# Rotary embedding of a two-layer-block kernel on 8 cores: the partition swap read from PSUM on VectorE in place of a permutation matmul

**Profile.** The page is one execution under the profiler, slowest core; times in us unless marked ns, Lnnn a source line. Parts: engine busy times, 40 slices in busy tenths (PEclk is TensorE's granted clock), DMA queues, the critical chain, the costliest instruction groups (busy, mean ns, idle before and its releaser), DMA issues.

```text
span 3584.3 us, 55321 instructions; the slowest of 8 cores (3561.1 to 3584.3 us)
## 1 busy us (share of the span) xinstructions
PE 3351.7 (94%) x18357; PEld 1778.9 (50%) x18708; DVE 2445.3 (68%) x5447; ACT 1206.6 (34%) x1888; POOL 120.2 (3%) x106
## 2 busy tenths in 40 slices
PE   6999988898888899879999999999999999999996
PEld 2776755565555555434444444444444444444442
DVE  1443459888888776548666666666677777766667
ACT  1111139999999766525100000000011111100103
POOL 0000000000000111110000000000000000000000
PEclk9999989999999999999999999999999999999998
DMA  9623214345555855569211111131122222211114
GB/s 166 117 52 73 54 39 70 65 71 76 64 80 72 140 117 106 118 181 316 68 39 39 39 39 39 42 104 61 62 83 97 86 97 86 74 51 38 62 37 167
DMA packets 267780, 303.50 MB, mean 85 GB/s; under 512 B 180208, under 2 KB 190576, under 8 KB 257648
## 3 DMA queue, kind: packets, MB, share of 16 engines
q1 hardware_dynamic: 259632, 262.19, 29.7%
q0 software_dynamic: 7872, 37.75, 6.6%
HBM read 238.16 MB, written 71.43 MB: 86 GB/s over the span
## 4 chain that ended last, share of the span: by engine, by line
PE 80%; issue 6%; DMA 5%; DVE 5%; ACT 3%; SPq 0%; DVEq 0%; POOL 0%; ACTq 0%; another core or an unknown queue 0%; POOLq 0%
PE ps L559 34%; PE ps L574 16%; PE ps L398 6%; PE ps L429 5%; PE ps L495 4%; PE ps L455 4%; PE ps L393 3%; PE ps L387 3%; PE ps L471 2%; DMA rd<-rr 2%; DVE Sbig L825 2%; ACT PTs L659 1%; DMA xw<-xres_in 1%; PE ps L498 1%; DMA wk<-wk_in 1%
## 5 line engine op out<-in xcount | busy, mean ns | idle before, releaser
L559 PE MATMUL ps<-x2T,dec 128*128 128x512 bf16 x5519 | 1212.2, 379 | 16.9 <-ACT x2T L680 8.2
L559 PEld LDWEIGHTS ps<-x2T,dec 128*128 128x128 bf16 x5632 | 551.3, 98 | 677.0 <-issue 14.4
L574 PE MATMUL ps<-dec,hT 128*128 128x512 bf16 x2603 | 573.6, 379 | 11.9 <-DVE hT L1009 3.2
L825 DVE TENSOR_SCALAR_CACHE_REDUCE Sbig<-ps 128x1024 f32<-128x1024 f32 (+3 forms) x464 | 500.3, 1106 | 61.5 <-PE ps L429 24.1
L574 PEld LDWEIGHTS ps<-dec,hT 128*128 128x128 bf16 x2656 | 259.3, 98 | 326.2 <-issue 18.3
L733 ACT ACTIVATE sil<-ps 128x512 f32<-128x512 f32 x176 | 95.7, 594 | 966.6 <-PE ps L559 959.7
L429 PE MATMUL ps<-K,Qt 128*128 128x512 bf16 (+2 forms) x1180 | 358.8, 366 | 37.6 <-DVE Sbig L825 22.4
L495 PE MATMUL ps<-PTs,V 128*128 128x384 bf16 (+3 forms) x1190 | 343.5, 348 | 51.3 <-ACT Oraw L648 26.7
L881 DVE TENSOR_SCALAR dec<-X 128x512 uint16<-128x512 uint16 x792 | 183.4, 288 | 275.6 <-PE ps L574 173.9
L893 DVE TENSOR_TENSOR dec<-dec,X 128x2048 bf16<-128x2048 f16 x264 | 323.5, 1225 | 28.6 <-DVE dec L891 1.4
L891 DVE TENSOR_TENSOR dec<-dec,sgn 128x2048 uint16<-128x2048 uint16 x264 | 323.5, 1225 | 28.4 <-DVE sgn L887 0.9
(11 more groups left out here) (105 smaller groups left out, 2903.2 us busy)
## 6 DMA issues: line engine op xcount, KB each, us to landing
X<-units_in SPq DMA_DIRECT2D x264, 256.0 KB, 2.6
Rsb<-rd SPq DMA_DIRECT2D x64, 256.0 KB, 7.0
xs<-x_in POOLq DMA_DIRECT2D x7, 2048.0 KB, 18.5
x2d<-r SPq DMA_DIRECT2D x12, 1024.0 KB, 6.3
wq<-wq_in POOLq DMA_DIRECT2D x4, 2048.0 KB, 83.4
qd<-Qst SPq DMA_DIRECT2D x64, 128.0 KB, 1.9
Qt<-qd SPq DMA_DIRECT2D x16, 512.0 KB, 8.7
ond<-Ost SPq DMA_DIRECT2D x16, 512.0 KB, 8.8
```

Of the source, the lines that this page charges most:

```text
L559: ins = te.matmul(bank(4 * (m % 2) + 2 * up + half), wt[:, n, 128 * b:128 * b + 128], x2T[:, 4 * n + b, 512 * half:512 * half + 512], star ...
L574: ins = te.matmul(bank(tt), hT[:, 11 * n + b, 128 * tt:128 * tt + 128], wt[:, n, :], start=(b == 0 and n == 0), stop=(b == 10 and n == 3))
L825: v.tensor_scalar(S_row(s)[:, 1024 * e:1024 * e + wid], sbuf2(n)[:, :wid], -SCALE, None, ALU.mult, ALU.min, accum_out=mm[:, s % 4, e:e + 1 ...
```

**Starting point.**

| what | value |
|---|---|
| span of the profiled execution, its own time | 3584.3 us, 3586.21 us |
| spans of the 8 cores | 3561.1 to 3584.3 us |
| PE, DVE, ACT busy over the span | 94%, 68%, 34% |
| PE share of the chain that ended last | 80% |
| DVE busy in the five windows of 80 us from 80 to 480 us | 29.85 to 37.81 us |
| PE waits for wk transfers at the start | 28.7 us in 4 waits, the only PE wait above 1.0 us before 499 us |
| rotary on DVE per K or Q job | three instructions of 128x512 f32, 692, 690 and 692 ns |
| granted clock from 505 to 530 us | 0.50; DVE busy 4.37 to 4.52 us of each 5 us there |

**Task.**

```python
q = (x @ Wq.T).reshape(b, s, H, DH)      # s 4096, D 2048, H 16, KVH 4, DH 128
k = (x @ Wk.T).reshape(b, s, KVH, DH)
v = (x @ Wv.T).reshape(b, s, KVH, DH)
q = q * cos + _rotate_half(q) * sin      # rotate_half: concatenate([-t[half:], t[:half]])
k = k * cos + _rotate_half(k) * sin
...
scores = einsum('bhqd,bhkd->bhqk', q, k) * DH ** -0.5
scores = where(iq >= ik - 128, scores, -inf)
out = einsum('bhqk,bhkd->bhqd', softmax(scores), v) @ Wo.T
x = layernorm(x + out)
...
h = silu(x @ w_gate.T) * (x @ w_up.T)    # weights dequantised from 4 bits, inner size 5632
y = h @ w_down.T
x = layernorm(x + y / rms(y))
```

**Change tried.** The permutation matrix, its transfer, the 96 permutation matmuls and ScalarE's 96 copies that fed them are removed. VectorE now reads the other 64 partitions of the job's own PSUM bank: two multiplies by sin, of 64 partitions each, whose source partitions lie 64 away from those written, then the multiply by cos of the whole bank into an SBUF tile, then the add of the two SBUF tiles. That is four instructions for three. Jobs take eight banks in turn instead of four, and a bank is free after the multiply by cos (vC) rather than after the add (vR).

```diff
@@ -47,6 +47,12 @@
     ROPE_RANK.append(_n)
     _n += _j[0] != "V"
 NROPE = _n
+V_RANK = []
+_n = 0
+for _j in JOBS:
+    V_RANK.append(_n)
+    _n += _j[0] == "V"
+NVJ = _n
 JOB_END = {}
 for _n, _j in enumerate(JOBS):
     JOB_END[(_j[0], _j[1])] = _n + 1
...
@@ -173,7 +178,7 @@
     xs = [sb(f"xs{b}", 160 + 16 * b, [128, 16, 512], BF16) for b in range(2)]
     tab = [sb(f"tab{b}", 192 + 4 * b, [128, 2, 512], F32) for b in range(2)]
     t1 = sb("t1", 200, [128, 512], F32)
-    qtmp = [sb(f"qtmp{b}", 202 + b, [128, 512], BF16) for b in range(2)]
+    t2 = sb("t2", 202, [128, 512], F32)
     Qst = [sb(f"Qst{b}", 204 + b, [128, 2, 2, 128], BF16) for b in range(2)]
 
     Sbig = [sb(f"Sbig{b}", 64 + 16 * b, [128, 4096], F32) for b in range(2)]
...
@@ -356,29 +360,21 @@
 
         @blk.tensor
         def _(te):
-            te.wait_ge(dCon, 32)
-
-            def swap(j):
-                q = ROPE_RANK[j]
-                te.wait_ge(aA, j + 1)
-                if q >= 2:
-                    te.wait_ge(vR, q - 1)
-                te.matmul(bank(4 + q % 2), pswap[:], qtmp[q % 2][:],
-                          start=True, stop=True).then_inc(tSw, 1)
+            te.wait_ge(dCon, 16)
 
             for j, (kind, sp, x) in enumerate(JOBS):
-                out = bank(j % 4)
+                out = bank(j % 8)
                 if kind == "K" and sp >= 1 and x == 0:
                     te.wait_ge(dX[sp % 2], 16 * ((sp + 1) // 2))
                 if kind == "V" and sp == 0 and x == 0:
                     te.wait_ge(dWv, 16)
                 if kind == "Q" and sp == 0 and x % 2 == 0:
                     te.wait_ge(dWq[x // 2], 16)
-                if j >= 4:
-                    if JOBS[j - 4][0] == "V":
-                        te.wait_ge(aA, j - 3)
+                if j >= 8:
+                    if JOBS[j - 8][0] == "V":
+                        te.wait_ge(aA, V_RANK[j - 8] + 1)
                     else:
-                        te.wait_ge(vR, ROPE_RANK[j - 4] + 1)
+                        te.wait_ge(vC, ROPE_RANK[j - 8] + 1)
                 if kind == "K":
                     for c in range(16):
                         if sp == 0 and x == 0 and c % 4 == 0:
...
@@ -400,12 +396,8 @@
                                             own_blocks(xs[sp % 2][:, c, :]),
                                             start=(c == 0), stop=(c == 15))
                 ins.then_inc(tJ, 1)
-                if j >= 1 and JOBS[j - 1][0] != "V":
-                    swap(j - 1)
-            swap(NJ - 1)
-
-
-            te.wait_ge(aA, NJ)
+
+            te.wait_ge(aA, NVJ)
             te.wait_ge(vR, NROPE)
             for s in range(NROW + 9):
                 for kind, e in PLAN[s]:
...
@@ -591,14 +583,9 @@
         @blk.scalar
         def _(sc):
             for j, (kind, sp, x) in enumerate(JOBS):
-                q = ROPE_RANK[j]
-                sc.wait_ge(tJ, j + 1)
                 if kind == "V":
-                    sc.activation(Vs[sp][:, x, :], bank(j % 4), AF.Copy).then_inc(aA, 1)
-                else:
-                    if q >= 2:
-                        sc.wait_ge(tSw, q - 1)
-                    sc.activation(qtmp[q % 2][:], bank(j % 4), AF.Copy).then_inc(aA, 1)
+                    sc.wait_ge(tJ, j + 1)
+                    sc.activation(Vs[sp][:, x, :], bank(j % 8), AF.Copy).then_inc(aA, 1)
 
             def exp_piece(s, x):
                 u, hh = divmod(s, 4)
...
@@ -775,27 +762,28 @@
                 if x == 0:
                     v.wait_ge(dTab[sp % 2], 16 * (sp // 2 + 1))
                 cos, sin = tab[sp % 2][:, 0, :], tab[sp % 2][:, 1, :]
-                src, swp = bank(j % 4), bank(4 + q % 2)
+                src = bank(j % 8)
                 if kind == "Q":
                     cos = own_blocks(cos).unsqueeze(1).broadcast_to([128, 2, 2, 128])
                     sin = own_blocks(sin).unsqueeze(1).broadcast_to([128, 2, 2, 128])
                     src = src.rearrange("p (h t q) -> p h t q", h=2, t=2)
-                    swp = swp.rearrange("p (h t q) -> p h t q", h=2, t=2)
                     tmp = t1[:].rearrange("p (h t q) -> p h t q", h=2, t=2)
+                    own = t2[:].rearrange("p (h t q) -> p h t q", h=2, t=2)
                     n = 8 * sp + x
                     dst = Qst[n % 2][:]
                 else:
-                    tmp = t1[:]
+                    tmp, own = t1[:], t2[:]
                     dst = Ks[sp][:, x, :]
-                v.wait_ge(tSw, q + 1)
+                v.wait_ge(tJ, j + 1)
                 if q >= 1:
                     v.wait_ge(vR, q)
-                v.tensor_tensor(tmp, swp, sin, ALU.mult)
-                v.tensor_tensor(src, src, cos, ALU.mult).then_inc(vC, 1)
+                v.tensor_tensor(tmp[0:64], src[64:128], sin[0:64], ALU.mult)
+                v.tensor_tensor(tmp[64:128], src[0:64], sin[64:128], ALU.mult)
+                v.tensor_tensor(own, src, cos, ALU.mult).then_inc(vC, 1)
                 v.wait_ge(vC, q + 1)
                 if kind == "Q" and n >= 2:
                     v.wait_ge(dQs[n % 2], 16 * (n // 2))
-                v.tensor_tensor(dst, src, tmp, ALU.add).then_inc(vR, 1)
+                v.tensor_tensor(dst, own, tmp, ALU.add).then_inc(vR, 1)
 
 
             v.wait_ge(tJ, NJ)
...
@@ -1090,7 +1078,6 @@
         @blk.sync
         def _(sy):
             sy.dma_start(out=ident[:], in_=ident_in[:, :]).then_inc(dCon, 16)
-            sy.dma_start(out=pswap[:], in_=pswap_in[:, :]).then_inc(dCon, 16)
             for sp in range(2):
                 sy.dma_start(out=tab[sp][:], in_=tab_in[sp]).then_inc(dTab[sp], 16)
 
```

More of the change, by code:

```diff
@@ L150, in build_program @@
     identf_in = inp("identf_in", [128, 128], F32)
-    pswap_in = inp("pswap_in", [128, 128], BF16)
     units_in = inp("units_in", [132, 128, 1024], U16)
@@ L222, in build_program @@
     ident = sb("ident", 206, [128, 128], BF16)
-    pswap = sb("pswap", 206.25, [128, 128], BF16)
     identf = sb("identf", 169, [128, 128], F32)
@@ L258, in build_program @@
     dQs = [sem("dQsA"), sem("dQsB")]
-    tJ, tSw, aA, vC, vR = sem("tJ"), sem("tSw"), sem("aA"), sem("vC"), sem("vR")
+    tJ, aA, vC, vR = sem("tJ"), sem("aA"), sem("vC"), sem("vR")
     dQt = [sem("dQtA"), sem("dQtB")]
@@ L1364 @@
     units = units.reshape(132, 128, 1024)
-    pswap_np = np.zeros((128, 128), dtype=BF)
-    for a in range(128):
-        pswap_np[(a + 64) % 128, a] = 1.0
     ident_np = np.eye(128, dtype=np.float32).astype(BF)
@@ L1391 @@
             "xres_in": np.ascontiguousarray(own[:, :, pi_d]),
-            "ident_in": ident_np, "identf_in": np.eye(128, dtype=np.float32), "pswap_in": pswap_np, "units_in": units,
+            "ident_in": ident_np, "identf_in": np.eye(128, dtype=np.float32), "units_in": units,
         })
```

**Estimate beforehand.** The prediction took TensorE's own work to bound the projection stage. From 3591.3 us it took 20 us for the permutation matmuls and 2 us for the hand-over to attention, giving 3569 us, with a range of 3561 to 3579 us.

**Outcome.** New time over old: 0.9932, so faster.

The changed kernel is faster by 0.7%: the ratio of its time to that of the kernel before is 0.9932 (95% interval 0.9911 to 0.9952). On the 3591.3 us before that is 3567 us. The ratio leaves out executions in which one half of the chip ran at a lower clock; medians over all executions were 3578.51 us (11) and 3594.66 us (10). The profiled execution took 3566.26 us, and its cores span 3551.0 to 3564.9 us (before 3561.1 to 3584.3 us).

The account below looks back on a forecast made before the run.

Parts of the forecast that it names:

- 20 us for the permutation matmuls: Projection stage: each permutation matmul takes 0.21 us of TensorE's 3.71 us Q job pitch; removing it from 96 jobs saves 20 us.
- a shorter wait before attention: From last projection job to attention's first matmul: one rotary chain left instead of two, 5.1 to about 3.1 us, saving 2 us.
- ScalarE's copies give nothing: Projection stage: TensorE sets the pace, so removing ScalarE's copies saves nothing by itself.
- VectorE's fourth instruction fits: Projection stage: half-partition multiplies cost as much as whole ones, so the chain of about 2.9 us fits the 3.50 us pitch.
- the stretch at half clock behind the hand-over: Behind 503 us, where VectorE carries the work at half clock: nothing changes.
- 1 or 2 us lost to the weight transfers at the start: Start of the kernel: the weight transfers might take back 1 or 2 us of the gain.
- the eight banks give nothing by themselves: Projection stage: only TensorE's own work is on the path, so eight banks save nothing by themselves.
- the slow case: Projection stage: shifted multiplies at half speed, 1.38 us each, chain 4.3 us, over the pitch; kernel ends at about 3624 us.

**Why the prediction was right.**

The forecast was 3569 us (3561 to 3579), and the ratio puts the changed kernel at 3567 us. The sum was 20 us for the permutation matmuls and 2 us for a shorter wait before attention. Both terms are found in the traces, the second a little smaller; two steps beside the sum were off.

**The main cause.** In the projection stage TensorE is the full engine (80.00 of 80 us busy after, 79.53 before), and 96 permutation matmuls were taken from its stream. Each was worth 0.21 us: the pitch of the Q jobs went from 3.71 to 3.50 us. With 96 plain matmuls of that size put back on a version whose jobs take four banks in turn, without any copy on ScalarE, the kernel went from 0.9926 to 0.9994 of the time before. Attention, which starts at 481.7 us in the changed kernel, then started at 501.6 and 502.2 us on the two cores where TensorE waited for no bank, and at 504.5 us in the median, with 1.3 to 2.9 us of such waits on the other six. With 288 of them no core waited for a bank, and attention started 61.9 us later than in the changed kernel, 0.215 us each. The Trainium skill, page "TensorE: Matmul & The Clock Gate", section "Step-by-step: what each phase is for", says that a matmul streams one moving column per cycle; the estimate by it is 512 / 2.4 GHz = 0.213 us, and these runs agree at a granted clock of 1.00.

**ScalarE's copies give nothing.** The prediction said so. The run with one matmul per job put back had no copies and was no faster than the kernel before (0.9994, 0.9978 to 1.0010).

**The hand-over to attention.** This is the time from the end of the last projection job to attention's first matmul. The prediction took 2 us from it, from 5.1 to 3.1 us. Measured on the slowest cores: 5.06 us before and 3.38 us after, 1.7 us less. The chain of four instructions takes 2.95 us, and 0.43 us pass before and behind it. This term is read from the traces; no run changed it alone. Before, two rotary chains were still to be run after the last job, because each permutation matmul stood behind the next job's matmuls; after, one is, since nothing stands between a job and its chain.

**VectorE's fourth instruction fits.** The prediction took 2.9 us for the chain against a pitch of 3.50 us. Measured: 2.95 us, and 0.53 us idle in each pitch. The step it rests on, that a multiply of 64 partitions with its source 64 partitions away costs as much as a whole one, holds: 693 and 684 ns against 692 ns.

**Behind the hand-over and at the start.** The prediction left the stretch at half clock behind the hand-over as it was. TensorE's granted clock is 0.50 there for about 25 us in both kernels, and VectorE is busy 4.37 to 4.52 us of each 5 us before and 4.37 to 4.42 us after. The prediction allowed 1 or 2 us lost to the weight transfers at the start; TensorE's wait for them was 28.3 us (28.7 before), and no later transfer held it up on that core.

**A step that was off: the eight banks give nothing by themselves.** With the changed kernel put back to four banks attention started at 487.1 us instead of 481.7 us. In the first Q jobs, between 100 and 165 us, VectorE waits for stores of Q tiles to land, while inputs are still being loaded: in single waits of up to 8.0 us in that run and 8.5 us in the changed kernel. Four banks passed 0.7 to 5.9 us of it on to TensorE, by core; eight passed on none. The prediction took from the slowest core of the kernel before that TensorE waited for no bank. That core had no such wait, but four others had, 0.6 to 1.5 us each, and their projections ended about 2 us later than on the rest. In the changed kernel all cores end them within 1.2 us, so these 2 us were won too. They are no part of the forecast's sum, and on the core that it was read from they do not arise. The room has also shrunk: VectorE was idle for 1.55 of each 3.71 us before and is for 0.53 of each 3.50 us after. The timed difference of the run with four banks (0.9926 against 0.9932) is inside its interval, so the banks' worth is shown in the traces, not in the time.

**A step that was off: the price of the slow case.** The prediction priced multiplies at half speed as if each Q job then took as long as VectorE's chain, 38 us over the kernel before. (Its sum for that case, 3591.3 + 38 - 7, gives 3622 us and not the 3624 us stated.) A run in which the two half multiplies were done twice, with a chain of 4.56 us, would by that way of counting lose 64 us against the changed kernel; it lost about 18 us and was still not slower than the kernel before (0.9982, 0.9965 to 0.9999). VectorE fell behind in the Q jobs and caught up in the K and V jobs, which with eight banks cost TensorE 3.2 to 5.2 us, by core; what was left at the end made TensorE wait 18.3 to 21.6 us at the hand-over, against 3.5 to 3.7 us in the changed kernel.

**What stays open.** The stage between the start of attention and the feed-forward block takes 1183 to 1208 us, by core and execution, in the kernels before and after, and in the execution profiled with the long chain 1174 to 1191 us. There the feed-forward block started at 1683 us, as in the changed kernel, though attention had started 23 us later; the 18 us that this run lost are seen in the timed ratios alone. In windows of 100 us between 1400 and 1600 us TensorE's granted clock was between 0.88 and 1.00, by core, in the kernels before and after. So a shift of a few microseconds at the start of attention cannot be followed to the end of a single execution, and only the timed ratios tell it. What sets that scatter was not tried.

**What to carry to other kernels.**

Where one engine is full over a whole stage, a small instruction in its stream is worth its pitch times its count, whatever other engines do for it: read the pitch between starts (0.21 us), not the duration shown (0.38 us). Work moved to another engine must fit the pitch of the full one on average over what the buffers span, not in every job; what does not fit falls due at the next hand-over. More buffers cover single late transfers, and they are worth more as the room of the engine that empties them shrinks: look at the longest wait of that engine, not at its mean load, and look on every core, as the slowest one may be free of it.

**What the runs showed of the hardware.**

A VectorE multiply that reads partitions 64 to 127 of PSUM and writes partitions 0 to 63 of SBUF, 64 x 512 f32, takes 693 ns, the one in the other direction 684 ns, and a whole 128 x 512 multiply from PSUM to SBUF without a shift 692 ns: halving the partitions and moving them by 64 together neither save nor cost. The Trainium skill, page "Vector Engine (DVE) Microarchitecture Reference", section "The reshape front-end and per-opcode configuration", states that an instruction on 33 to 64 partitions can write either half of the partitions and cannot straddle them; the two forms used here are of that kind.

A 128 KB store to HBM that lands in 1.8 to 2.4 us at the median, by core, took up to 13.8 us on one core of the changed kernel, and up to 12.7 to 14.7 us over the eight. VectorE's waits for these stores lie where the 2 MB input transfers are still running:

```profile
L1098 SPq DMA_DIRECT2D qd<-Qst x64: 319/320/378, 95.2 to 481.1; - x64
...
DMA to landing us min/median/max: 1.8/2.4/13.8
```
